# Switched LSTM on eight cores: another order of TensorE's work in a step

## The chip, the cores and the metric

The kernel runs on the eight NeuronCores of one Trainium2 chip. Each core has a matrix engine (TensorE; PE for its matmuls, PEld for its weight loads), a vector engine (VectorE, DVE), a scalar engine (ScalarE, ACT), GpSimd (POOL), and SyncE (SP), which issues the DMAs here. The engines run independently and wait for each other on semaphores; each takes its own instructions in program order. Every core runs the convolution over all 32 sequences, for the batch norm, and the rest for 4 of them; no core sends anything to another. The metric is device time in microseconds of the slowest core.

## The reference

An audio tower: a convolution with ReLU and batch norm, an attention block, and a switched LSTM, the last two added to what comes in. What the change touches is the LSTM. It has four cells (modules) with weights of their own; at each of the 496 positions one is chosen per sequence by an argmax over logits that are made of h, c and x, and only its gates count:

```python
def step(carry, x_t):
    h, c = carry
    sel_in = jnp.concatenate([h, c, x_t], axis=-1)
    logits = sel_in @ W_sel.T + b_sel
    onehot = jax.nn.one_hot(jnp.argmax(logits, axis=-1), Sx, dtype=x_t.dtype)
    g_all = jnp.einsum('bi,sgi->bsg', x_t, W_ih) + jnp.einsum('bh,sgh->bsg', h, W_hh) + b_ih + b_hh
    g = jnp.einsum('bsg,bs->bg', g_all, onehot)
    h2, c2 = _lstm_activate(g, c)      # sigmoid(f) * c + sigmoid(i) * tanh(g), sigmoid(o) * tanh(c2)
    return ((h2, c2), h2)
```

h and c have 128 elements a sequence, the inputs are fp32, and the four gates of a module have 512 columns. Each step needs the h of the step before.

## The kernel before, in words

Convolution, attention and the second layer norm take the first part of the program and are not changed. The LSTM part follows, 496 steps one after the other (t), in groups of four; the position in the group is tt = t % 4.

All four modules are computed, and the right one is picked afterwards. The state hs is the stationary side of a matmul: its columns are the (step, sequence, half) slots of the group so far, 8 for one step, so a matmul at position tt loads 8 * (tt + 1) columns, 8 to 32. The weights wh of a module move through. Module s writes rows 32s to 32s + 31 of a PSUM bank, so that the four modules use four separate 32-column strips of the array. The 128 hidden elements are cut into two halves, so a bank holds 64 columns for each gate. Three pairs of banks, one pair member for even and one for odd groups, hold the gates: g_ig (i and g, 128 columns), g_lf (4 logits and f, 68 columns) and g_o (64 columns). `state_part` (L1003) makes eight calls for each of them, `c_logits` (L1010) adds the part of the logits that c makes, `x_part` (L977) and `bias_part` (L970, a bf16 matmul with a 128-column stationary side) add x and bias for a whole group ahead of time; `prepare` spreads these over the four steps of the group before. An fp32 matmul call shows as two loads and two matmuls in the trace, a bf16 one as one of each.

In a step, ScalarE first takes the logits (over, L1076, whose sum behind tells how many modules lie behind), then the tanh of f (tf, L1077), of i and g (tig, L1080) and of o (to, L1084); sigmoids are made of tanhs, with halved weights. VectorE makes the selection matrix (sel, L1103), vv = (tf + 1) * c rows (L1109), uu = (tig_i + 1) * tig_g (L1114) and c2 = uu + vv (L1119, for the next step's rows). TensorE then picks and turns: `turn` (L1016) multiplies vv, uu and to, 128 rows of (module, slot), by the columns of sel, which leaves the chosen module's values with the hidden elements on the partitions, 64 rows at a time. The turns of vv and uu add up to the chosen c, the turn of to is the chosen o; both lie in free columns of g_lf and g_o. ScalarE takes the tanh of the chosen c (tc, L1087) and copies c (cs, L1088); VectorE writes h (hs, L1122).

vv needs the old c on the rows of all modules. That is the copy cr (L1065): one matmul of c2 with the whole of sel, 128 columns wide, into a bank of its own. VectorE waits for it ahead of vv (s_crep).

Nothing plans the order: it is the order in which the program is written, for each engine. TensorE's in a step is: logits of c, f with logits, i and g, o (L1003 three times), then the x and bias parts for the next group, the turns of vv, uu and o, and the copy of c.

## Time and profile before

| | us |
|---|---|
| median of 2 timed runs | 1604.74 (1604.4 to 1605.08) |
| the profiled execution, its own time | 1559.74 |
| its span, on the slowest core (5) | 1557.8 |
| spans of the other seven cores | 1528.3 to 1553.1 |
| first to last write of h, core 5 | 323.76 to 1555.25 |
| TensorE busy, core 5 | 1486.1 (95%) |
| VectorE busy, core 5 | 635.4 (41%) |
| ScalarE busy, core 5 | 689.7 (44%) |

The profile is of one execution, shown for its slowest core, with a span from the first to the last instruction; the times are of other executions without a profile. Matmuls overlap, and a group of matmuls of one kind is shown as one row with the time from its first start to its last end, so TensorE's busy share says when it had something in hand and not how fast it was. Ends of matmuls are modelled.
### The profile page before, as it was taken

The page shows a single profiled execution, that of the slowest core. Times are in us where ns is not written, and L with a number is a line of the kernel's source. Part 1 is how long each engine was busy: PE and PEld are TensorE (multiplying, and loading weights), DVE is VectorE, ACT ScalarE, POOL GpSimd, SP SyncE. Part 2 cuts the span into 40 slices and gives each one's busy share as a digit, 9 for nine tenths or more (in the row PEclk, how much of TensorE's full clock was granted, in tenths as well). Part 3 has the DMA queues.
Part 4 walks back from the last instruction along what each step waited for, and adds up shares of the span by engine and source line. Part 5 has one row for each costly group of instructions (what it writes and reads, how often), then busy time and mean ns, then how long its engine had stood idle before and what let it go on. Part 6 is the DMA issues. An engine that isn't in the chain of part 4 may idle for free.

```text
span 1557.8 us, 94726 instructions; the slowest of 8 cores (1528.3 to 1557.8 us)
## 1 busy us (share of the span) xinstructions
PE 1486.1 (95%) x43210; PEld 1196.2 (77%) x43210; DVE 635.4 (41%) x2783; ACT 689.7 (44%) x3750; POOL 66.6 (4%) x172
## 2 busy tenths in 40 slices
PE   8978999999999999999999999999999999999998
PEld 3335666678888888888888888888888888888887
DVE  1255467333333334334333444433433433433343
ACT  2253467634444444444433444444444444444444
POOL 4021111000000000000000000000000000000000
PEclk9995589899999999999988999999999999999999
DMA  9134122000000000000000000000000000000000
GB/s 225 66 40 40 27 29 29 1 4 4 7 5 6 4 6 4 6 5 6 5 6 4 6 5 6 5 7 4 6 4 7 4 6 5 6 4 7 5 5 7
DMA packets 13580, 24.47 MB, mean 16 GB/s; under 512 B 2284, under 2 KB 10620, under 8 KB 12924
## 3 DMA queue, kind: packets, MB, share of 16 engines
q1 hardware_dynamic: 13180, 18.40, 6.6%
q8 instruction: 340, 5.57, 1.5%
q14 instruction: 60, 0.49, 0.1%
HBM read 11.29 MB, written 1.02 MB: 8 GB/s over the span
## 4 chain that ended last, share of the span: by engine, by line
issue 74%; PE 5%; POOL 1%; POOLq 0%; DVE 0%; ACT 0%; DVEq 0%
PE g_ig L1003 1%; PE g_lf L1016 1%; PE cr L1065 1%; POOL ob L959 1%; PE g_lf L1003 1%; PE g_o L1003 0%; PE g_lf L1010 0%; PE fill L966 0%; PE g_ig L977 0%; PE g_o L1016 0%; PE g_o L977 0%; PE g_lf L977 0%; PE g_ig L970 0%; PE cr L1025 0%; POOLq L902 0%
## 5 line engine op out<-in xcount | busy, mean ns | idle before, releaser
L1003 PE MATMUL g_ig<-wh,hs 128*16 128x128 f32 (+3 forms) x7920 | 322.8, 276 | 0.8 <-issue 0.4
L1103 DVE TENSOR_SCALAR sel<-kc,behind 128x32 f32<-128x32 f32 x495 | 119.7, 242 | 441.9 <-ACT over L1076 441.9
L1076 ACT ACTIVATE over<-g_lf 128x4 f32<-128x4 f32 x495 | 86.3, 174 | 359.8 <-PE g_lf L1003 359.8
L1003 PE MATMUL g_o<-wh,hs 128*16 128x64 f32 (+3 forms) x7920 | 222.6, 221 | 12.0 <-issue 11.5
L1003 PE MATMUL g_lf<-wh,hs 128*16 128x68 f32 (+3 forms) x7920 | 220.0, 225 | 1.5 <-issue 0.7
L1065 PE MATMUL cr<-c,sel 128*128 128x64 f32 x988 | 217.1, 301 | 1.1 <-issue 1.0
L1003 PEld LDWEIGHTS g_ig<-wh,hs 128*16 128x16 f32 (+3 forms) x7920 | 204.6, 101 | 6.7 <-issue 4.6
L1087 ACT ACTIVATE tc<-g_lf 128x4 f32<-128x4 f32 x496 | 85.9, 173 | 277.8 <-PE g_lf L1016 277.8
L1003 PEld LDWEIGHTS g_o<-wh,hs 128*16 128x16 f32 (+3 forms) x7920 | 181.9, 101 | 19.6 <-issue 18.2
L1122 DVE SCALAR_TENSOR_TENSOR hs<-g_o,tc 128x4 f32<-128x4 f32 x496 | 80.8, 163 | 235.2 <-ACT tc L1087 229.1
L1016 PEld LDWEIGHTS g_lf<-sel,vv 128*64 128x64 f32 x1980 | 105.2, 136 | 80.3 <-issue 29.3
L1080 ACT ACTIVATE tig<-g_ig 128x128 f32<-128x128 f32 x496 | 138.2, 279 | 46.7 <-PE g_ig L1003 12.6
L1065 PEld LDWEIGHTS cr<-c,sel 128*128 128x128 f32 x988 | 148.7, 189 | 10.2 <-issue 1.3
L1016 PE MATMUL g_lf<-sel,vv 128*64 128x4 f32 x1980 | 143.3, 208 | 12.6 <-issue 2.3
L1016 PE MATMUL g_lf<-sel,uu 128*64 128x4 f32 x1980 | 139.2, 206 | 3.6 <-issue 2.6
L1003 PEld LDWEIGHTS g_lf<-wh,hs 128*16 128x16 f32 (+3 forms) x7920 | 133.0, 100 | 5.2 <-issue 4.5
L1114 DVE SCALAR_TENSOR_TENSOR uu<-tig 128x64 f32<-128x64 f32 x496 | 112.0, 226 | 60.8 <-ACT tig L1080 21.6
L1016 PE MATMUL g_o<-sel,to 128*64 128x4 f32 x1980 | 134.1, 200 | 2.6 <-issue 2.5
L1084 ACT ACTIVATE to<-g_o 128x64 f32<-128x64 f32 x496 | 111.4, 225 | 21.2 <-PE g_o L1003 19.3
L1119 DVE TENSOR_TENSOR c<-uu,vv 128x64 f32<-128x64 f32 x494 | 111.1, 225 | 17.0
L1010 PE MATMUL g_lf<-wc,cs 128*16 128x4 f32 (+3 forms) x3960 | 115.8, 175 | 1.0 <-issue 0.9
L721 DVE TENSOR_REDUCE nm<-s 124x1 f32<-124x496 f32 x128 | 86.0, 674 | 62.2 <-PE s L580 61.2
(151 smaller groups left out, 2048.3 us busy)
## 6 DMA issues: line engine op xcount, KB each, us to landing
X<-x_dram SPq DMA_DIRECT2D x31, 250.0 KB, 11.0
q_stack<-parts SPq DMA_DIRECT2D x24, 124.0 KB, 4.7
k_stack<-parts SPq DMA_DIRECT2D x24, 124.0 KB, 7.2
wx<-w_ih_dram SPq DMA_DIRECT2D x1, 1040.0 KB
wh<-w_hh_dram SPq DMA_DIRECT2D x1, 1040.0 KB
out_dram<-ob SPq DMA_DIRECT2D x15, 64.0 KB, 1.6
kc<-consts_dram SPq DMA_DIRECT2D x1, 338.0 KB, 17.7
aw<-attn_w_dram SPq DMA_DIRECT2D x1, 256.0 KB, 17.6
```

Source lines behind the costliest of these rows:

```text
L721: nc.vector.tensor_reduce(nm[h % 2][:, k:k + 1], s_bank[k % 2][0:CH, 0:T], AX, ALU.max, negate=True).then_inc(s_max, 1)
L1003: last = nc.tensor.matmul(bank[32 * s:32 * s + m, 0:n], hs[:, at:at + m], wh[:, s, half, cols], start=False, stop=True, skip_group_check=True)
L1010: nc.tensor.matmul(g_lf[t // GROUP % 2][32 * s:32 * s + m, 0:S], cs[:, at:at + m], wc[:, s, :], start=False, stop=False, skip_group_check= ...
L1016: last = nc.tensor.matmul(bank[HF * half:HF * (half + 1), :], stat[:, :], which[:, half:ROW:2], start=False, stop=True, skip_group_check=True)
L1065: nc.tensor.matmul(cr[:, 0:HF], picked[:, :], (c2 if t else uu)[:, :], start=True, stop=True).then_inc(s_crep, 1)
L1076: nc.scalar.activation(over[:, :], lf[:, 0:S], ACT.Relu, accum_out=behind[:, :]).then_inc(s_m, 1)
L1080: nc.scalar.activation(tig[:, :], ig[:, 0:2 * HF], ACT.Tanh).then_inc(s_tig, 1)
L1084: nc.scalar.activation(to[:, :], o[:, 0:HF], ACT.Tanh).then_inc(s_to, 1)
L1087: nc.scalar.activation(tc[:, :], chosen_c(t), ACT.Tanh).then_inc(s_hin, 1)
L1103: nc.vector.tensor_scalar(sel[tt][:, :].rearrange("p (s w) -> p s w", s=S)[:, :, ROW * nxt:ROW * (nxt + 1)], const(K_PICK)[:, ROW * tt:ROW ...
L1114: nc.vector.scalar_tensor_tensor(uu[:, :], tig[:, 0:HF], 1.0, tig[:, HF:2 * HF], ALU.add, ALU.mult).then_inc(s_u, 1)
L1119: nc.vector.tensor_tensor(c2[:, :], uu[:, :], vv[:, :], ALU.add).then_inc(s_c2, 1)
```

## The change

Four things move, all in the LSTM part:

- The copy of c to rows is issued one step later and behind the state matmuls of i and g: `c_to_rows(t - 1)` in step t. What vv reads in a step is now made in that step.
- The state matmuls of the output gate come behind the copy and wait for the tanh of f. f and o share a bank now, g_lfo (4 + 64 + 64 columns), and TensorE may write to it again only when ScalarE has read f.
- The x parts for the next group (i with g, 128 columns, and logits with f and o, now one part of 132 columns instead of 68 and 64) are issued in four pieces of four calls: one piece in front of the turns and one behind them at positions 1 and 2. The bias parts, two instead of three, come last in the step at position 0.
- The chosen c and o get banks of their own (hc, ho), and their turns begin with start=True instead of adding to cleared columns.

```diff
@@ -912,8 +912,8 @@
...
-            g_ig, g_lf, g_o = ([ps(f"{n}{i}", on=p) for i in range(2)] for n in ("g_ig", "g_lf", "g_o"))
-            cr, fill = ps("cr", on=p), ps("fill", on=p)
+            g_ig, g_lfo = ([ps(f"{n}{i}", on=p) for i in range(2)] for n in ("g_ig", "g_lfo"))
+            hc, ho, cr, fill = (ps(n, on=p) for n in ("chosen_c", "chosen_o", "cr", "fill"))
@@ -931,13 +931,6 @@
...
-            def chosen_c(t):
-                at = HF + S + B * (t % GROUP)
-                return g_lf[t // GROUP % 2][:, at:at + B]
-
-            def chosen_o(t):
-                return g_o[t // GROUP % 2][:, HF + B * (t % GROUP):HF + B * (t % GROUP + 1)]
-
@@ -979,43 +972,43 @@
...
                 def prepare(k, stage):
-                    ig, lf, o = g_ig[k % 2], g_lf[k % 2], g_o[k % 2]
                     if stage == 0:
-                        bias_part(ig, IG)
-                        bias_part(lf, LF)
-                        bias_part(o, O)
-                        x_part(ig, IG, k, 0)
-                    if stage == 1:
-                        x_part(ig, IG, k, 1)
-                        x_part(lf, LF, k, 0)
-                    if stage == 2:
-                        x_part(lf, LF, k, 1)
-                        x_part(o, O, k, 0)
-                    if stage == 3:
-                        x_part(o, O, k, 1)
-
-
-                def state_part(bank, t, cols):
+                        bias_part(g_ig[k % 2], IG)
+                        bias_part(g_lfo[k % 2], LFO)
+                    elif stage < 3:
+                        x_part(g_ig[k % 2], IG, k, stage - 1)
+                    else:
+                        x_part(g_lfo[k % 2], LFO, k, stage - 3)
+
...
+                def state_part(bank, first, t, cols):
                     n, m = cols.stop - cols.start, ROW * (t % GROUP + 1)
                     for half in range(2):
...
-                            last = nc.tensor.matmul(bank[32 * s:32 * s + m, 0:n], hs[:, at:at + m], wh[:, s, half, cols],
+                            last = nc.tensor.matmul(bank[32 * s:32 * s + m, first:first + n], hs[:, at:at + m], wh[:, s, half, cols],
...
-                def turn(bank, stat, which):
+                def turn(bank, stat, which, start=True, stop=True):
                     for half in range(2):
-                        last = nc.tensor.matmul(bank[HF * half:HF * (half + 1), :], stat[:, :], which[:, half:ROW:2],
-                                                start=False, stop=True, skip_group_check=True)
+                        last = nc.tensor.matmul(bank[HF * half:HF * (half + 1), 0:B], stat[:, :], which[:, half:ROW:2],
+                                                start=start, stop=stop, skip_group_check=True)
                     return last
+
+                def picked(t):
+                    return sel[t % GROUP] if t else const(K_SEL0)
+
+                def c_to_rows(t):
+                    at_least(pe, s_c2, t)
+                    nc.tensor.matmul(cr[:, 0:HF], picked(t)[:, :], (c2 if t else uu)[:, :], start=True, stop=True).then_inc(s_crep, 1)
 
                 pe.wait_ge(s_sc, SCALED)
                 pe.wait_ge(s_bz, BIAS_STEPS)
@@ -1025,68 +1018,67 @@
...
-                for stage in range(GROUP):
+                for stage in range(5):
                     prepare(0, stage)
...
-                    ig, lf, o = g_ig[k % 2], g_lf[k % 2], g_o[k % 2]
+                    ig, lfo = g_ig[k % 2], g_lfo[k % 2]
                     if t:
 
                         pe.wait_ge(s_cc, t)
                         c_logits(t)
 
                         pe.wait_ge(s_h, t)
-                        state_part(lf, t, LF).then_inc(s_f, 1)
-                        state_part(ig, t, IG).then_inc(s_ig, 1)
-                        state_part(o, t, O).then_inc(s_o, 1)
+                        state_part(lfo, 0, t, LF).then_inc(s_f, 1)
+                        state_part(ig, 0, t, IG).then_inc(s_ig, 1)
+                        c_to_rows(t - 1)
+
+                        pe.wait_ge(s_tf, t)
+                        state_part(lfo, S + HF, t, O).then_inc(s_o, 1)
+                        if k + 1 < GROUPS and tt in (1, 2):
+                            prepare(k + 1, 2 * tt - 1)
                     else:
                         nc.tensor.matmul(cr[:, 0:HF], hs[:, 0:C], hs[:, 0:HF], start=True, stop=True).then_inc(s_ig, 1)
-                    if k + 1 < GROUPS:
-                        prepare(k + 1, tt)
 
                     nxt = (tt + 1) % GROUP
-                    picked = sel[tt] if t else const(K_SEL0)
-                    which = picked[:, ROW * nxt:ROW * (nxt + 1)]
+                    which = picked(t)[:, ROW * nxt:ROW * (nxt + 1)]
 
                     if t:
                         pe.wait_ge(s_sel, t)
                         pe.wait_ge(s_v, t)
-                        turn(chosen_c(t), vv, which)
+                        turn(hc, vv, which, stop=False)
 
                     pe.wait_ge(s_u, t + 1)
-                    turn(chosen_c(t), uu, which).then_inc(s_hc, 1)
+                    turn(hc, uu, which, start=t == 0).then_inc(s_hc, 1)
 
                     pe.wait_ge(s_to, t + 1)
-                    turn(chosen_o(t), to, which).then_inc(s_hin, 1)
-                    if t + 1 < T:
-                        if t:
-
-                            pe.wait_ge(s_c2, t)
-                        nc.tensor.matmul(cr[:, 0:HF], picked[:, :], (c2 if t else uu)[:, :], start=True, stop=True).then_inc(s_crep, 1)
+                    turn(ho, to, which).then_inc(s_hin, 1)
+                    if k + 1 < GROUPS and tt < 3:
+                        prepare(k + 1, 2 * tt)
 
...
                         act.wait_ge(s_o, t)
-                    nc.scalar.activation(to[:, :], o[:, 0:HF], ACT.Tanh).then_inc(s_to, 1)
+                    nc.scalar.activation(to[:, :], lfo[:, S + HF:S + 2 * HF], ACT.Tanh).then_inc(s_to, 1)
...
-                    nc.scalar.activation(tc[:, :], chosen_c(t), ACT.Tanh).then_inc(s_hin, 1)
+                    nc.scalar.activation(tc[:, :], hc[:, 0:B], ACT.Tanh).then_inc(s_hin, 1)
...
-                    nc.vector.scalar_tensor_tensor(seq_slots(hs, t + 1, 1)[:, 0, :], chosen_o(t), 0.5, tc[:, :], ALU.add, ALU.mult).then_inc(s_h, 1)
+                    nc.vector.scalar_tensor_tensor(seq_slots(hs, t + 1, 1)[:, 0, :], ho[:, 0:B], 0.5, tc[:, :], ALU.add, ALU.mult).then_inc(s_h, 1)
```

TensorE, a step at position 2 of its group, before (the state is 24 columns wide; kc, sel, wx, wh, wc are constants, selection and weights; xN is the number of matmul calls):

```order
L1010 MATMUL g_lf<-wc,cs 24x4 x4
L1003 MATMUL g_lf<-wh,hs 24x68 x8
L1003 MATMUL g_ig<-wh,hs 24x128 x8
L1003 MATMUL g_o<-wh,hs 24x64 x8
L977 MATMUL g_lf<-wx,xz 32x68 x4
L977 MATMUL g_o<-wx,xz 32x64 x4
L1016 MATMUL g_lf<-sel,vv 64x4 x2
L1016 MATMUL g_lf<-sel,uu 64x4 x2
L1016 MATMUL g_o<-sel,to 64x4 x2
```

and in the changed kernel:

```order
L996 MATMUL g_lfo<-wc,cs 24x4 x4
L989 MATMUL g_lfo<-wh,hs 24x68 x8
L989 MATMUL g_ig<-wh,hs 24x128 x8
L1011 MATMUL cr<-c,sel 128x64
L989 MATMUL g_lfo<-wh,hs 24x64 x8
L970 MATMUL g_lfo<-wx,xz 32x132 x4
L1002 MATMUL chosen_c<-sel,vv 64x4 x2
L1002 MATMUL chosen_c<-sel,uu 64x4 x2
L1002 MATMUL chosen_o<-sel,to 64x4 x2
L970 MATMUL g_lfo<-wx,xz 32x132 x4
```

The copy cr went from the end of the step to a place between i with g and the output gate, the output gate (64 columns of g_lfo) stands behind it, and of two x parts one stands ahead of the turns and one behind.

TensorE, a step at position 0 and the first rows of the next, before:

```order
L1010 MATMUL g_lf<-wc,cs 8x4 x4
L1003 MATMUL g_lf<-wh,hs 8x68 x8
L1003 MATMUL g_ig<-wh,hs 8x128 x8
L1003 MATMUL g_o<-wh,hs 8x64 x8
L970 MATMUL g_ig<-bp,place 128x128
L970 MATMUL g_lf<-bp,place 128x68
L970 MATMUL g_o<-bp,place 128x64
L977 MATMUL g_ig<-wx,xz 32x128 x4
L1016 MATMUL g_lf<-sel,vv 64x4 x2
L1016 MATMUL g_lf<-sel,uu 64x4 x2
L1016 MATMUL g_o<-sel,to 64x4 x2
L1065 MATMUL cr<-c,sel 128x64
```

and in the changed kernel, the same step:

```order
L996 MATMUL g_lfo<-wc,cs 8x4 x4
L989 MATMUL g_lfo<-wh,hs 8x68 x8
L989 MATMUL g_ig<-wh,hs 8x128 x8
L1011 MATMUL cr<-c,sel 128x64
L989 MATMUL g_lfo<-wh,hs 8x64 x8
L1002 MATMUL chosen_c<-sel,vv 64x4 x2
L1002 MATMUL chosen_c<-sel,uu 64x4 x2
L1002 MATMUL chosen_o<-sel,to 64x4 x2
L963 MATMUL g_ig<-bp,place 128x128
L963 MATMUL g_lfo<-bp,place 128x132
```

Three bias calls and four x calls stood between the output gate and the turns; now nothing stands there, two bias calls follow the turns, and the copy is ahead of the output gate as in every step.

## Rows read from the trace of the kernel before

**Rows 1.** The page: part 1 (busy us, share, instructions), part 3 (packets, MB, share).
```profile
PE 1486.1 (95%) x43210; PEld 1196.2 (77%) x43210; DVE 635.4 (41%) x2783; ACT 689.7 (44%) x3750; POOL 66.6 (4%) x172
...
q8 instruction: 340, 5.57, 1.5%
```

**Rows 2.** Busy time, first to last write of h: window, length, engines, granted clock, DMA.
```profile
323.76:1555.25 1231.49, 1188.98 (x40912) 1027.55 (x40911) 484.94 (x2474) 532.88 (x3466) 9.03 (x15) 0.99 0.02 5
```

**Rows 3.** Timeline, a step at position 3: start us, us, engine, instructions, idle before.
```profile
1405.77 0.16 DVE L1122 SCALAR_TENSOR_TENSOR hs<-g_o,tc 128x4 f32<-128x4 f32 x1 [0.70 <-ACT tc L1087]
...
1406.26 0.62 PE L1003 MATMUL g_ig<-wh,hs 128*32 128x128 f32 x16
...
1406.60 0.35 PEld L1003 LDWEIGHTS g_o<-wh,hs 128*32 128x32 f32 x16
1406.68 0.22 ACT L1077 ACTIVATE tf<-g_lf 128x64 f32<-128x64 f32 x1
1406.70 0.41 PE L1003 MATMUL g_o<-wh,hs 128*32 128x64 f32 x16
1406.81 0.24 DVE L1103 TENSOR_SCALAR sel<-kc,behind 128x32 f32<-128x32 f32 x1 [0.88 <-ACT over L1076]
...
1406.95 0.28 ACT L1080 ACTIVATE tig<-g_ig 128x128 f32<-128x128 f32 x1
1406.96 0.21 DVE L1109 SCALAR_TENSOR_TENSOR vv<-tf,cr 128x64 f32<-128x64 f32 x1
...
1407.26 0.23 DVE L1114 SCALAR_TENSOR_TENSOR uu<-tig 128x64 f32<-128x64 f32 x1
...
1407.54 0.20 PEld L1016 LDWEIGHTS g_lf<-sel,uu 128*64 128x64 f32 x4
...
1407.68 0.26 PE L1016 MATMUL g_o<-sel,to 128*64 128x4 f32 x4
...
1407.88 0.43 PE L1065 MATMUL cr<-c,sel 128*128 128x64 f32 x2
...
1408.08 0.16 DVE L1122 SCALAR_TENSOR_TENSOR hs<-g_o,tc 128x4 f32<-128x4 f32 x1 [0.33 <-ACT tc L1087]
1408.24 0.12 PEld L1010 LDWEIGHTS g_lf<-wc,cs 128*8 128x8 f32 x8
```

**Rows 4.** Timeline, a step at position 0.
```profile
1418.23 0.16 DVE L1122 SCALAR_TENSOR_TENSOR hs<-g_o,tc 128x4 f32<-128x4 f32 x1 [0.33 <-ACT tc L1087]
...
1418.68 0.62 PE L1003 MATMUL g_ig<-wh,hs 128*8 128x128 f32 x16
...
1419.12 0.41 PE L1003 MATMUL g_o<-wh,hs 128*8 128x64 f32 x16
...
1419.46 0.10 PEld L970 LDWEIGHTS g_ig<-bp,place 72*128 72x128 bf16 x1
...
1419.68 0.43 PE L977 MATMUL g_ig<-wx,xz 128*32 128x128 f32 x8
...
1420.04 0.20 PEld L1016 LDWEIGHTS g_lf<-sel,vv 128*64 128x64 f32 x4 [0.20 <-issue]
...
1420.15 0.20 PEld L1016 LDWEIGHTS g_lf<-sel,uu 128*64 128x64 f32 x4
...
1420.70 0.16 DVE L1122 SCALAR_TENSOR_TENSOR hs<-g_o,tc 128x4 f32<-128x4 f32 x1 [0.53 <-ACT tc L1087]
```

**Rows 5.** Timeline of VectorE over two steps, positions 1 and 2.
```profile
1430.65 0.16 DVE L1122 SCALAR_TENSOR_TENSOR hs<-g_o,tc 128x4 f32<-128x4 f32 x1 [0.54 <-ACT tc L1087]
...
1435.22 0.16 DVE L1122 SCALAR_TENSOR_TENSOR hs<-g_o,tc 128x4 f32<-128x4 f32 x1 [0.33 <-ACT tc L1087]
```

**Rows 6.** Busy time of a stretch at the lower clock.
```profile
806.96:830.86 23.90, 23.90 (x505) 19.93 (x504) 5.96 (x31) 6.98 (x44) 0.00 (x0) 0.50 0.01 3
```

**Rows 7.** Busy time between two gaps, and the timeline's row behind the second.
```profile
1401.35:1405.03 3.68, 3.31 (x128) 2.96 (x127) 1.76 (x9) 1.67 (x11) 0.00 (x0) 1.00 0.02 4
...
1405.10 0.23 PEld L1016 LDWEIGHTS g_lf<-sel,vv 128*64 128x64 f32 x4 [0.61 <-issue]
```

More of the change, by code:

```diff
@@ L36 @@
 IG, LOGITS, LF = slice(0, 2 * HF), slice(2 * HF, 2 * HF + S), slice(2 * HF, 3 * HF + S)
-F, O, FO = slice(2 * HF + S, 3 * HF + S), slice(3 * HF + S, 4 * HF + S), slice(2 * HF + S, 4 * HF + S)
+O, FO, LFO = slice(3 * HF + S, 4 * HF + S), slice(2 * HF + S, 4 * HF + S), slice(2 * HF, 4 * HF + S)
 GATES = 4 * HF + S
@@ L1071, in _ @@
                     k = t // GROUP
-                    ig, lf, o = g_ig[k % 2], g_lf[k % 2], g_o[k % 2]
+                    ig, lfo = g_ig[k % 2], g_lfo[k % 2]
                     if t:
                         act.wait_ge(s_f, t)
-                        nc.scalar.activation(over[:, :], lf[:, 0:S], ACT.Relu, accum_out=behind[:, :]).then_inc(s_m, 1)
-                        nc.scalar.activation(tf[:, :], lf[:, S:S + HF], ACT.Tanh).then_inc(s_tf, 1)
+                        nc.scalar.activation(over[:, :], lfo[:, 0:S], ACT.Relu, accum_out=behind[:, :]).then_inc(s_m, 1)
+                        nc.scalar.activation(tf[:, :], lfo[:, S:S + HF], ACT.Tanh).then_inc(s_tf, 1)
                     act.wait_ge(s_ig, t + 1)
```

4 lines of the change are left out of this document (2 added, 2 removed).

## Prediction

> **What bounds the kernel now.** I read the page first, then the mean of a step, then the timeline of single steps, where alone a limit of 10 ns shows. The page says that TensorE is busy for 95% of the span [rows 1]. That share decides nothing here, because its matmuls overlap: what matters is which engine ends the wait for h in each step. The LSTM runs from the first write of h to the last in 1231.49 us [rows 2]; these are 495 steps, so one takes 2.488 us on average.
>
> The timeline of a step at position 3 of its group [rows 3] shows the chain, h to h in 2.31 us. The i and g matmuls end at 1406.88 (1406.26 + 0.62). Their tanh starts 0.07 later and ends at 1407.23, uu follows at 1407.26 and ends at 1407.49, the turn of uu loads 0.05 later at 1407.54, and 0.54 after that load the next h starts, at 1408.08. Beside this chain lie vv (done at 1407.17, 0.09 before uu begins), the output gate's matmuls, and the copy of c to rows, cr. The copy runs from 1407.88 to 1408.31, after the turns and while tanh(c) and h are made, and so costs about nothing today: the load for the next state matmuls would have to wait for h anyway.
>
> At position 0 the step takes 2.47 us [rows 4]: there bias and x parts stand between the gates and the turns, vv's turn loads only at 1420.04 and uu's 0.11 behind it. TensorE's order holds this step. Positions 1 and 2 take 4.57 us together [rows 5]. An undisturbed group of four is thus 2.47 + 4.57 + 2.31 = 9.35 us, and 123.75 groups would be 1157 us. The stage takes 74 us more.
>
> Two things make up the 74. A stretch of 23.90 us ran at a granted clock of 0.50 [rows 6], the lower level, 1.2 GHz; its 31 VectorE instructions are 6.2 steps, which at 2.34 would have taken 14.5 us, so it cost 9.4. The rest, some 65 us, I give to TensorE's instruction stream. Between two gaps that no semaphore explains, 1401.35 to 1405.03, lie 128 matmuls and 127 loads, and the second gap is 0.61 us [rows 7]; of the 21 places from 1396 to 1474 us that lie 256 instructions apart, semaphore waits counted, fifteen show such a gap. The page has 340 instruction packets of 16 KB beside 86,420 matmuls and loads [rows 1], one for 254. The stage's 81,823 [rows 2] make 320 such places, so 65 us is 0.20 us for each.
>
> **The change, part by part.**
>
> *The copy of c moves behind the i and g matmuls.* This is the large term. Two rows give its price. First, a matmul batch of another width does not overlap the one before. The bias load (128 columns wide, after 32-wide state matmuls) starts at 1419.46, 0.07 before those matmuls end at 1419.53, and the 64-wide load of vv's turn starts 0.07 before the 32-wide x matmuls end at 1420.11 [rows 4]. So cr's load comes at 1406.88 - 0.07 = 1406.81. Second, cr takes 0.43, and the next load comes 0.36 after cr's start, 1408.24 against 1407.88 [rows 3]. So cr is ready at about 1407.25 and the next batch, now the output gate, loads at 1407.18.
>
> vv needs cr. With 0.06 for the semaphore (rows show 0.05 to 0.07 from engine to engine) it starts at 1407.31 instead of 1406.96. uu stands behind it on VectorE. vv itself started 0.15 after sel [rows 3], so uu starts 0.15 after vv at the earliest, 1407.46, and at the latest when vv has ended, 1407.53; before, it was 1407.26. I take 0.20 later, the end nearest to the row of sel and vv, and keep 0.27 for the range. The turn of uu moves with it to 1407.74, and h to 1408.28.
>
> Taken away from the end of the step, cr gives back little. In this step h ended at 1405.93 and the i and g matmuls began 0.33 later; at position 0 it is 0.29, from 1418.39 to 1418.68 [rows 4]. I credit 0.03 at position 3 and 0.02 for positions 1 and 2 together, with nothing to 0.05 a step as bounds.
>
> *The output gate goes behind the forget tanh and behind cr.* The wait on the tanh costs nothing: it ends at 1406.90 and TensorE is in cr until 1407.18. But the 16 matmuls now run from 1407.18 to about 1407.61 (0.41 as before and 0.02 for a first batch whose load nothing covers), so the output tanh starts at 1407.68, ends 0.22 later at 1407.90, and its turn loads at 1407.95, 0.03 before its matmuls, which take 0.26. That brings the chosen o to VectorE at 1408.29, level with tanh(c). If vv cost less than I say, this second path would still hold the step at 1408.29.
>
> *x parts half before the turns.* At positions 1 and 2 eight x matmuls stand between the output gate and vv's turn. Sixteen of 128 columns take 0.44 to issue (1406.26 to 1406.70), so the sixteen 64-column gate matmuls issue in 0.22 and eight of 128 columns in 0.22. They start at 1407.43, end at 1407.83, vv's turn loads 0.07 earlier at 1407.76, and uu's turn 0.11 later [rows 4], at 1407.87. That is 0.13 behind the 1407.74 above. The other half, behind the turns, fits: from the o turn to the next h there are about 0.5 us, eight matmuls and the change of width need some 0.4. Bias at the end of position 0 is smaller still. I cost both at nothing; without that cover they would cost 0.05 to 0.1 in three of four steps.
>
> *Position 0 loses its x and bias in front of the turns.* That frees the wait that makes it 2.47 today, and the copy takes it back: h to h becomes position 3's sum with matmuls that begin 0.03 earlier, 2.48.
>
> *Fewer instructions.* f and o share one x part and one bias: 158 matmul calls per group instead of 167, or 5% fewer blocks of 256, 302 instead of 320. Shared or apart, the columns streamed are the same.
>
> **The sum.** Position 0: 2.48 for 2.47, +0.01. Positions 1 and 2: 0.20 + 0.13 each, less 0.02, +0.64. Position 3: 0.21 - 0.03, +0.18. Together +0.83 us a group, and over 123.75 groups +103 us. The bounds are +0.70 (vv picked up sooner, all credit at the head) and +0.97 (uu only after vv's end), +87 and +120.
>
> Against it stand the 65 us of gaps. In front of the output gate TensorE now waits about half a microsecond in cr and its changes of width, where instructions can queue up, so a gap that falls into the gate and x matmuls, where the 0.61 was, should be partly covered. Nothing in the trace prices this. Bounds are 0.20 each as now (302 x 0.20 = 60, 5 us less) and none at all (65 less). I take half, 0.10, since the covered places are about half of a step's instructions: 30 us, 35 less. By the Trainium skill, Runtime: NRT & Kernel Launch, section Instruction fetch mechanics, crossing a 16 KiB block of 256 instructions is mostly hidden; the trace agrees on the 256 and not on the hiding, and by that rule the sum would be +103 with nothing to gain back.
>
> So +68 us. On the profiled execution's own 1559.74 that is 1628. The timed runs stand 45 us above that execution, at 1604.74, and nothing shown tells why; I carry the difference over and predict 1604.7 + 68 = **1673 us**, 4% slower.
>
> **Rivals.**
> *Faster: cr's weights load under the i and g matmuls.* Then cr follows them at 1406.70 with no change-of-width gap, is ready about 1407.03, and vv is out of uu's way; the point is 1407.05, from where a later cr moves uu. Positions 1 to 3 keep their time, position 0 drops to 2.28: -0.22 a group, -27 us, and with 5 to 35 us of gaps saved 1543 to 1573. For it speaks that within one width loads do run ahead: those of the output gate begin at 1406.60, 0.28 before the i and g matmuls end [rows 3]. Against it: at both changes in rows 4 the load waits to 0.07 before the end. The Trainium skill, TensorE: Matmul & The Clock Gate, Part 2, says that loads are pulled ahead of matmuls in flight; by that rule this rival holds, and the trace agrees only between batches of one width. Chance 0.05.
>
> *No change: nearly all gaps vanish and the shift is at its low end.* 87 - 65 = +22, 1627. For it: TensorE waits more everywhere. Against: gaps as long as 0.61 exceed most waits. Chance 0.11.
>
> *Slower still: the gaps stay and the clock falls more often.* 103 - 5 = +98, and three more stretches like that of rows 6 add 28: 1731. For it: the same matmuls are spread over longer steps. Against: one such stretch in the whole stage. Chance 0.15.
>
> The forecast keeps 0.69. About 2% is what a measurement of this kernel tells from no change, 1573 to 1637. The range goes from the low shift with most gaps gone (+87 - 55, 1637) to the high shift with gaps as now (+120 - 5, 1720). Slower by over 2%: 0.69 + 0.15 = 0.84; within 2%: 0.11; faster: 0.05.
>
> **What the new profile would show.** vv waits for the cr matmul and uu starts 0.15 to 0.22 behind vv; cr's load 0.07 before the i and g matmuls end; undisturbed steps near 2.48, 2.61, 2.61 and 2.49 by position; uu's turn held by x at positions 1 and 2; shorter gaps at every 256th instruction. I am wrong if vv still starts before tanh of i and g ends, if position 0 falls below 2.4, or if the gaps stay at 0.20.

## The result and the profile after

Timed beside each other, the changed kernel takes 1665.91 us (median of 11 runs) and the kernel before 1576.81 (median of 10): ratio 1.0548, 95% interval 1.0486 to 1.0609. The ratio is over executions in the faster of the program's two states, the medians over all of them. The profiled execution of the changed kernel took 1674.52 us, before 1559.74. The two runs of before that stand ahead of the prediction, 1604.4 and 1605.08, were at the upper end of what it does: in later comparisons its median was 1558.73 (19 runs) and 1564.04 (11).

The page of the changed kernel, slowest core (7): part 1, the slices of the granted clock, part 3, and from part 5 the group of vv (busy, mean ns | idle before it and its releaser), beside [rows 1]:

```profile
PE 1587.3 (95%) x41102; PEld 1144.4 (68%) x41102; DVE 639.4 (38%) x2783; ACT 711.4 (43%) x3750; POOL 66.7 (4%) x172
...
PEclk9985599799799999999999998897979999999998
...
q8 instruction: 323, 5.29, 1.3%
...
L1101 DVE SCALAR_TENSOR_TENSOR vv<-tf,cr 128x64 f32<-128x64 f32 x495 | 109.4, 221 | 179.4 <-PE cr L1011 179.4
```

TensorE is as "busy" as before, and the bound has moved all the same: vv now waits 179 us for the copy to rows, 0.36 a step, which it did not before. There are 17 instruction packets fewer, and slices at 0.7 and 0.8 in the granted clock of the LSTM stage, which begins at slice 8.

Busy time from the first to the last write of h, and in three stretches at the lower clock (us, engines PE, PEld, DVE, ACT, POOL, granted clock, DMA), beside [rows 2, 6]:

```profile
323.23:1670.15 1346.92, 1290.71 (x38832) 976.30 (x38830) 488.94 (x2474) 554.72 (x3466) 9.06 (x15) 0.94 0.02 5
...
1031.70:1055.59 23.89, 23.76 (x474) 17.73 (x466) 5.76 (x29) 6.48 (x40) 0.00 (x0) 0.50 0.01 3
1123.86:1147.75 23.89, 23.76 (x474) 17.73 (x466) 5.76 (x29) 6.48 (x40) 0.00 (x0) 0.50 0.01 2
1318.42:1325.25 6.83, 6.83 (x148) 5.19 (x144) 1.54 (x8) 1.78 (x11) 0.00 (x0) 0.50 0.01 2
```

The stage grew from 1231.49 to 1346.92 us on the slowest cores, and has a mean clock of 0.94. There are 10 to 16 stretches at 0.50 on a core, 34 to 154 us in all; before it was 0 to 4 of them, 0 to 34 us. The profiled execution is no exception in this: its mean granted clock over the eight cores is 0.946, that of all executions of the changed kernel 0.938 to 0.951, and of the kernel before, in the later comparisons of ten executions or more, 0.953 to 0.970.

Timeline of the changed kernel (start, us, engine, instructions, idle before), a step at position 3, then rows of positions 0 to 2, beside [rows 3 to 5]:

```profile
1400.55 0.16 DVE L1114 SCALAR_TENSOR_TENSOR hs<-chosen_o,tc 128x4 f32<-128x4 f32 x1 [0.44 <-ACT tc L1079]
...
1401.03 0.62 PE L989 MATMUL g_ig<-wh,hs 128*32 128x128 f32 x16
...
1401.58 0.30 PEld L1011 LDWEIGHTS cr<-c,sel 128*128 128x128 f32 x2 [0.20 <-issue]
1401.58 0.43 PE L1011 MATMUL cr<-c,sel 128*128 128x64 f32 x2
1401.72 0.28 ACT L1072 ACTIVATE tig<-g_ig 128x128 f32<-128x128 f32 x1
1401.95 0.27 PEld L989 LDWEIGHTS g_lfo<-wh,hs 128*32 128x32 f32 x16
...
1402.13 0.22 DVE L1101 SCALAR_TENSOR_TENSOR vv<-tf,cr 128x64 f32<-128x64 f32 x1 [0.30 <-PE cr L1011]
1402.27 0.22 DVE L1106 SCALAR_TENSOR_TENSOR uu<-tig 128x64 f32<-128x64 f32 x1
...
1402.46 0.23 PEld L1002 LDWEIGHTS chosen_c<-sel,vv 128*64 128x64 f32 x4 [0.25 <-issue]
...
1402.57 0.23 PEld L1002 LDWEIGHTS chosen_c<-sel,uu 128*64 128x64 f32 x4
...
1402.72 0.20 PEld L1002 LDWEIGHTS chosen_o<-sel,to 128*64 128x64 f32 x4
...
1403.14 0.16 DVE L1114 SCALAR_TENSOR_TENSOR hs<-chosen_o,tc 128x4 f32<-128x4 f32 x1 [0.40 <-ACT tc L1079]
...
1405.70 0.16 DVE L1114 SCALAR_TENSOR_TENSOR hs<-chosen_o,tc 128x4 f32<-128x4 f32 x1 [0.40 <-ACT tc L1079]
...
1407.32 0.40 PE L970 MATMUL g_ig<-wx,xz 128*32 128x128 f32 x8
...
1407.65 0.20 PEld L1002 LDWEIGHTS chosen_c<-sel,vv 128*64 128x64 f32 x4 [0.20 <-issue]
...
1408.31 0.16 DVE L1114 SCALAR_TENSOR_TENSOR hs<-chosen_o,tc 128x4 f32<-128x4 f32 x1 [0.43 <-ACT tc L1079]
...
1410.93 0.16 DVE L1114 SCALAR_TENSOR_TENSOR hs<-chosen_o,tc 128x4 f32<-128x4 f32 x1 [0.44 <-ACT tc L1079]
```

The copy's load comes 0.07 before the i and g matmuls end (1401.65), the gate's load 0.37 after the copy's, and vv only after the copy, though the forget tanh has long been there. uu's operand tig is ready at 1402.00; uu stands behind vv until 1402.27. Then the turns follow one behind the other. Steps take 2.59, 2.56, 2.61 and 2.62 us here.

For all kernels below I use four figures. The **clean sum** is the 10th percentile of h to h at each position, summed over the four, from steps at the full clock; the **mean sum** is the mean of the same steps; both are averaged over the eight cores. The difference is what gaps cost. Then come the LSTM stage, first to last write of h, and the us of it at a clock of 0.50.

| | steps at positions 0 to 3 | clean sum | mean sum | stage, mean of cores | at 0.50, by core |
|---|---|---|---|---|---|
| before | 2.47, 2.28, 2.29, 2.30 | 9.34 | 9.83 | 1219.4 | 0 to 34 |
| after | 2.56, 2.60, 2.62, 2.58 | 10.37 | 10.41 | 1315.3 | 34 to 154 |

With 123.75 groups the clean steps cost 1.03 x 123.75 = 127 us, the gaps give back (0.49 - 0.03) x 123.75 = 57, and steps at the lower clock cost 27.7 us on average where it was 3.6: 127 - 57 + 24 = 94 of the 95.9 by which the stage grew. The gaps were expected to halve and went altogether, and the clock fell, which was in a rival only. The experiments take these three terms one by one.

### The profile page after: what moved, and what is told of

Its sections match the earlier page's. It is cut to its first block, busy times and chain, and to the rows that moved or that the text cites. A ratio compares the mean times of both kernels' runs of the same rounds, so it can differ in the third digit from the quotient of the medians.

```text
span 1672.7 us, 90510 instructions; the slowest of 8 cores (1621.1 to 1672.7 us)
## 1 busy us (share of the span) xinstructions
PE 1587.3 (95%) x41102; PEld 1144.4 (68%) x41102; DVE 639.4 (38%) x2783; ACT 711.4 (43%) x3750; POOL 66.7 (4%) x172
## 4 chain that ended last, share of the span: by engine, by line
issue 75%; PE 5%; POOL 1%; ACT 0%; POOLq 0%; DVE 0%; DVEq 0%
PE g_lfo L989 1%; PE g_ig L989 1%; PE chosen_c L1002 1%; PE cr L1011 1%; POOL ob L952 1%; PE g_ig L970 0%; PE g_lfo L970 0%; PE g_lfo L996 0%; PE fill L959 0%; PE chosen_o L1002 0%; ACT tc L1079 0%; PE g_ig L963 0%; PE cr L1018 0%; ACT cs L1080 0%; PE g_lfo L963 0%
## 5 line engine op out<-in xcount | busy, mean ns | idle before, releaser
L989 PE MATMUL g_lfo<-wh,hs 128*16 128x68 f32 (+7 forms) x15840 | 442.0, 232 | 0.0
L989 PEld LDWEIGHTS g_lfo<-wh,hs 128*16 128x16 f32 (+3 forms) x15840 | 261.6, 102 | 37.1
L1076 ACT ACTIVATE to<-g_lfo 128x64 f32<-128x64 f32 x496 | 110.7, 223 | 237.2 <-PE g_lfo L989 237.2
L1002 PEld LDWEIGHTS chosen_c<-sel,vv 128*64 128x64 f32 x1980 | 108.4, 140 | 120.1 <-issue 120.1
L1101 DVE SCALAR_TENSOR_TENSOR vv<-tf,cr 128x64 f32<-128x64 f32 x495 | 109.4, 221 | 179.4 <-PE cr L1011 179.4
L1002 PE MATMUL chosen_c<-sel,vv 128*64 128x4 f32 x1980 | 144.6, 210 | 29.3
L1002 PE MATMUL chosen_c<-sel,uu 128*64 128x4 f32 x1980 | 140.8, 202 | 0.1
L996 PE MATMUL g_lfo<-wc,cs 128*16 128x4 f32 (+3 forms) x3960 | 114.7, 176 | 26.7 <-ACT cs L1080 26.2
L1002 PE MATMUL chosen_o<-sel,to 128*64 128x4 f32 x1980 | 139.4, 203 | 0.0
L1002 PEld LDWEIGHTS chosen_c<-sel,uu 128*64 128x64 f32 x1980 | 111.9, 144 | 0.7
```

The costliest lines, as they stand in the source:

```text
L989: last = nc.tensor.matmul(bank[32 * s:32 * s + m, first:first + n], hs[:, at:at + m], wh[:, s, half, cols], start=False, stop=True, skip_g ...
L996: nc.tensor.matmul(g_lfo[t // GROUP % 2][32 * s:32 * s + m, 0:S], cs[:, at:at + m], wc[:, s, :], start=False, stop=False, skip_group_check ...
L1002: last = nc.tensor.matmul(bank[HF * half:HF * (half + 1), 0:B], stat[:, :], which[:, half:ROW:2], start=start, stop=stop, skip_group_check ...
L1076: nc.scalar.activation(to[:, :], lfo[:, S + HF:S + 2 * HF], ACT.Tanh).then_inc(s_to, 1)
L1101: nc.vector.scalar_tensor_tensor(vv[:, :], tf[:, :], 1.0, cr[:, 0:HF], ALU.add, ALU.mult).then_inc(s_v, 1)
```

## The experiments

**The copy to rows: undone alone, and done alone.** copyback is the changed kernel with the copy back at the step's end:

```diff
                         state_part(ig, 0, t, IG).then_inc(s_ig, 1)
-                        c_to_rows(t - 1)
-
...
                     turn(ho, to, which).then_inc(s_hin, 1)
+                    if t + 1 < T:
+                        c_to_rows(t)
```

> The changed kernel with one thing undone: the copy of c to rows stands at the end of the step again, behind the turn of o. If the copy between the gates sets the step (theory), position 0 falls from 2.57 to about 2.30 us; positions 1 to 3 fall less, since bias and half of the x parts now follow the copy and hold up the next step's state matmuls by 0.1 to 0.3: about 2.48, 2.6 and 2.55. If the output gate behind the tanh or the x parts set it (rival), position 0 stays at 2.57. On the gaps at every 256th TensorE instruction: theory (the wait ahead of the gate let the queue fill) says that they come back, a mean step 0.05 to 0.1 above the undisturbed one; rival (5% fewer instructions made them vanish) says that they stay away.

1570.9 us (10 runs), ratio 1.0079 [1.0042, 1.0117]. VectorE's timeline of copyback, writes of h at positions 3, 0, 1, 2 and 3:

```profile
1397.09 0.16 DVE L1114 SCALAR_TENSOR_TENSOR hs<-chosen_o,tc 128x4 f32<-128x4 f32 x1 [0.33 <-ACT tc L1079]
...
1399.41 0.16 DVE L1114 SCALAR_TENSOR_TENSOR hs<-chosen_o,tc 128x4 f32<-128x4 f32 x1 [0.33 <-ACT tc L1079]
...
1401.94 0.16 DVE L1114 SCALAR_TENSOR_TENSOR hs<-chosen_o,tc 128x4 f32<-128x4 f32 x1 [0.42 <-ACT tc L1079]
...
1404.55 0.16 DVE L1114 SCALAR_TENSOR_TENSOR hs<-chosen_o,tc 128x4 f32<-128x4 f32 x1 [0.43 <-ACT tc L1079]
...
1407.07 0.16 DVE L1114 SCALAR_TENSOR_TENSOR hs<-chosen_o,tc 128x4 f32<-128x4 f32 x1 [0.33 <-ACT tc L1079]
```

2.32, 2.53, 2.61, 2.52; clean sum 9.97 against 10.37. With the copy back, 4.7 of the 5.5 points of loss are gone. They are not all the chain's: of the 79 us by which the stage is shorter than the changed kernel's, the clean steps make 0.40 x 123.75 = 50, and most of the rest are the stretches at 0.50, of which copyback's stage has none on any core. And the other moves are not free: the clean sum is still 0.63 above before's 9.34, at positions 1 to 3, and what hides most of that in the time is the 0.48 of gaps that went. What I did not foresee: the mean sum is 9.98, so the gaps stayed away with the copy gone from the middle. TensorE's waiting in the copy was not what hid them.

copyonly is the kernel before with the copy moved and nothing else:

```diff
                         state_part(ig, t, IG).then_inc(s_ig, 1)
+                        at_least(pe, s_c2, t - 1)
+                        nc.tensor.matmul(cr[:, 0:HF], (sel[(t - 1) % GROUP] if t > 1 else const(K_SEL0))[:, :], (c2 if t > 1 else uu)[:, :], start=True, stop=True).then_inc(s_crep, 1)
                         state_part(o, t, O).then_inc(s_o, 1)
...
-                        nc.tensor.matmul(cr[:, 0:HF], picked[:, :], (c2 if t else uu)[:, :], start=True, stop=True).then_inc(s_crep, 1)
```

> The kernel before with one part of the change alone: the copy of c to rows behind the i and g matmuls, one step later; gate, x and bias parts in their old places and banks. Theory: the output gate starts 0.30 after the i and g matmuls end, and all x and bias of the step follow it ahead of the turns, so about 2.95 at position 0, 2.75, 2.65 and 2.59 at positions 1 to 3, a span some 180 us above the kernel before. Rival (the copy is harmless): 2.47, 2.28, 2.29, 2.31 as before. Gaps: theory says that they vanish with as many instructions as before; the rival of the count says 0.2 us at each as before.

1686.53 us in one run; steps 2.95, 2.72, 2.63, 2.58, clean sum 10.88, mean 10.89. With the instruction count of before (340 packets) the gaps are gone as well, so fewer instructions are not the reason either. And though its steps are the longest of all, it spent 7 to 17 us of its stage at 0.50: longer steps alone do not bring the clock down as in the changed kernel.

**The waits ahead of vv and of its turn.** Positions 0 and 3 were 0.08 to 0.09 longer than the forecast. On the way to vv's turn two places have two waits in a row, one ahead of vv and one ahead of the turn; in waits their order is swapped, in the changed kernel:

```diff
-                        pe.wait_ge(s_sel, t)
                         pe.wait_ge(s_v, t)
+                        pe.wait_ge(s_sel, t)
...
-                        dve.wait_ge(s_tf, t)
                         dve.wait_ge(s_crep, t)
+                        dve.wait_ge(s_tf, t)
```

> The changed kernel with two pairs of waits in the other order: VectorE waits for the copied rows first and for the forget tanh second ahead of vv, TensorE for vv first and for sel second ahead of vv's turn. The theory for the 0.09 us by which positions 0 and 3 exceed the forecast is that the late one of two semaphores is waited for by an instruction of its own, which costs some 0.06 more at vv and again at its turn. If so, positions 0 and 3 fall by 0.07 (2.50 and 2.52; the turn of o then holds them), positions 1 and 2 stay at 2.61 and 2.62 under the x parts: about 17 us less, 1%. If the 0.09 lies in TensorE's own work (rival), nothing moves.

1613.58 us (4 runs), ratio 1.0284 [1.0189, 1.0378]. Timeline of waits, the step at position 3:

```profile
1433.93 0.30 PEld L1011 LDWEIGHTS cr<-c,sel 128*128 128x128 f32 x2 [0.20 <-issue]
...
1434.41 0.22 DVE L1101 SCALAR_TENSOR_TENSOR vv<-tf,cr 128x64 f32<-128x64 f32 x1 [0.23 <-PE cr L1011]
1434.55 0.22 DVE L1106 SCALAR_TENSOR_TENSOR uu<-tig 128x64 f32<-128x64 f32 x1
1434.68 0.20 PEld L1002 LDWEIGHTS chosen_c<-sel,vv 128*64 128x64 f32 x4
...
1434.82 0.20 PEld L1002 LDWEIGHTS chosen_c<-sel,uu 128*64 128x64 f32 x4
...
1435.41 0.16 DVE L1114 SCALAR_TENSOR_TENSOR hs<-chosen_o,tc 128x4 f32<-128x4 f32 x1 [0.39 <-PE chosen_o L1002]
```

vv starts 0.48 after the copy's load (0.55 in the changed kernel), its turn loads 0.27 after vv's start (0.33), uu's turn comes 0.10 sooner, and now the chosen o ends the step: 2.46, 2.60, 2.62, 2.50. Positions 0 and 3 fell by 0.10 and 0.08; positions 1 and 2, which x holds, did not move. The trace shows how two waits are issued: the one that is written second is an instruction of its own (EVENT_SEMAPHORE, L1100 on VectorE and L1048 on TensorE, one a step on each), and the first goes with the instruction that waits. In the changed kernel the one for the copy starts at 1402.06, 0.07 ahead of vv, and the one for vv at 1402.39, 0.07 ahead of the turn's load. In waits both were done long before, 0.36 ahead of vv and of the load. So the wait that ends last, written first, saved 0.07 ahead of vv and 0.06 ahead of its turn. The time fell by more than the steps did: the stage is 48 us shorter than the changed kernel's, of which the clean steps make 0.18 x 123.75 = 22, and most of the rest are stretches at 0.50, 10 to 21 us on a core in waits.

**The gaps: less work in the step, or less ahead of the turns.** spread is the kernel before with position 0 left to the bias, and x over positions 1 to 3:

```diff
                         bias_part(o, O)
-                        x_part(ig, IG, k, 0)
                     if stage == 1:
-                        x_part(ig, IG, k, 1)
+                        x_part(ig, IG, k, 0)
                         x_part(lf, LF, k, 0)
                     if stage == 2:
-                        x_part(lf, LF, k, 1)
+                        x_part(ig, IG, k, 1)
                         x_part(o, O, k, 0)
                     if stage == 3:
+                        x_part(lf, LF, k, 1)
```

> The kernel before with bias alone in front of the turns at position 0 and its x parts spread over positions 1 to 3 (i,g and f; i,g and o; f and o), the copy left at the end of the step. If TensorE's work in front of the turns is what makes position 0 long (theory), it falls from 2.47 to 2.29 and the others stay at 2.28 to 2.31, since 16 x matmuls fit in front of vv's turn: 22 us less, a ratio of 0.986. Rival: the gaps at every 256th instruction eat the gain, since position 3 is denser now, and the time does not move.

1556.6 us (10 runs), ratio 0.9990 [0.9946, 1.0034]. The clean sum fell as meant, 9.34 to 9.15, and the mean sum stayed, 9.83 to 9.76. VectorE's timeline of spread, position 0 to position 3:

```profile
1401.51 0.16 DVE L1122 SCALAR_TENSOR_TENSOR hs<-g_o,tc 128x4 f32<-128x4 f32 x1 [0.33 <-ACT tc L1087]
...
1403.79 0.16 DVE L1122 SCALAR_TENSOR_TENSOR hs<-g_o,tc 128x4 f32<-128x4 f32 x1 [0.34 <-ACT tc L1087]
...
1406.08 0.16 DVE L1122 SCALAR_TENSOR_TENSOR hs<-g_o,tc 128x4 f32<-128x4 f32 x1 [0.34 <-ACT tc L1087]
...
1409.04 0.16 DVE L1122 SCALAR_TENSOR_TENSOR hs<-g_o,tc 128x4 f32<-128x4 f32 x1 [0.99 <-ACT tc L1087]
```

Two steps of 2.28 and 2.29, and one of 2.96 with a gap in it. What the steps gained, the gaps took. That suggested another theory: **supply**. TensorE's instructions come no faster than one in some 14.6 ns, 3.7 us for 256 (an estimate: spread's 9.76 us over the 668 instructions that the expectations count for a group; the trace has 665); gaps appear where the undisturbed steps ask for them faster. The rival is a price for each 256th instruction, covered where TensorE waits ahead of the output gate.

gateonly puts only that wait into the kernel before:

```diff
                         state_part(ig, t, IG).then_inc(s_ig, 1)
+                        pe.wait_ge(s_tf, t)
                         state_part(o, t, O).then_inc(s_o, 1)
```

> The kernel before with one edit: the matmuls of the output gate wait for the forget tanh, copy and x stay where they were. Theory (supply): the gate's matmuls start about 0.15 later at positions 1 to 3, clean steps 2.49, 2.45, 2.45, 2.45, sum 9.8 to 9.9, which is what the 668 instructions of a group ask for at 14.6 to 14.7 ns each, so that most of the gaps at every 256th instruction vanish into it and the time stays within 1% of before. Rival (gaps are a fixed cost per 256 instructions): the gaps stay at 0.42 to 0.5 us in a group on top of 9.85, +60 us. Second rival (the wait costs nothing as the gate was never on the path): sum 9.34, all as before.

Clean sum 9.92, mean 10.00; by position 2.75, 2.49, 2.39, 2.30, so the wait costs most where bias and x follow it, and not evenly as I had it. The gaps shrank to 0.08 and the stage grew by 17 us. The single time, 1612.12, is that of a core whose first write of h came at 368 us (298 to 331 on the others), with 215 us at 0.50 before it (51 to 126 on the others); it says nothing of the edit.

extra is copyback with more instructions ahead of the gate's wait:

```diff
                         state_part(ig, 0, t, IG).then_inc(s_ig, 1)
+                        for _ in range(16):
+                            nc.tensor.matmul(fill[0:32, 0:4], busy[:, 0:32], busy[:, 0:4], start=True, stop=True)
                         pe.wait_ge(s_tf, t)
```

> The kernel copyback with 16 tiny matmul calls (32 instructions, four columns each) added to every step ahead of the gate's wait for the forget tanh; their output is used by nothing. 760 instructions in a group of four instead of 632. Theory (supply at 14.6 ns per instruction): a group can't take less than 11.1 us against copyback's 9.97, LSTM stage 1370 us against 1236, +130 us. Rival (a fixed cost at every 256th instruction, covered while TensorE waits ahead of the gate): the tiny calls take 0.1 to 0.2 us of the time in which the gate waits; the group stays at 10.0 to 10.1, at most +15 us.

1752.36 us; clean sum 10.51, mean 10.99, so the gaps are back (0.48) in spite of the wait. The sum came within 1% of the supply theory's 11.1. But the calls also lengthened the clean steps by 0.54, which neither theory had, so this run alone does not decide. The stage's further 27 us are stretches at 0.50, up to 151 us on a core.

nox leaves the x parts of every group but the first out of the kernel before, so that its result is not the reference's, and adds no wait:

```diff
                 def x_part(bank, cols, k, half):
+                    if k:
+                        return
```

> The kernel before without the x parts of every group but the first (that part of the sum is left out): 96 instructions of 668 fewer in a group of four, nothing else changed, no wait added, the output gate still ahead of nothing that waits. Theory (supply at 14.6 ns per instruction): 572 instructions ask for 8.35 us, the steps need more, so the gaps at every 256th instruction vanish: clean steps 2.35, 2.28, 2.29, 2.29, sum about 9.2, mean within 0.1 of it, LSTM stage about 1140 us against 1210 to 1231. Rival (each 256th instruction costs 0.18 to 0.22 unless a wait ahead of the gate covers it): 2.2 of them in a group, mean 0.40 to 0.49 above the clean sum, stage about 1195 us.

2036.23 us, and the reason is the clock. Busy time of nox over 1580 us of its stage, slowest core (the granted clock, 0.50, is the third number from the end):

```profile
420.00:2000.00 1580.00, 1580.00 (x32378) 1351.25 (x32366) 447.88 (x2288) 516.31 (x3203) 8.58 (x15) 0.50 0.01 4
```

It went to 0.50 within the first 126 us of the stage on every core and never came back. In the few dozen steps before, the clean sum was 9.14, with no gaps (0.04). In noxfill, which leaves the same x parts out of the sum, two matmuls of 512 columns that nothing uses stand where they stood:

```diff
-                        prepare(k + 1, tt)
+                        if tt == 0:
+                            for bank, cols in ((g_ig, IG), (g_lf, LF), (g_o, O)):
+                                bias_part(bank[(k + 1) % 2], cols)
+                        keep_clock(512)
+                        keep_clock(512)
```

> As nox (the x parts of all groups but the first are left out of the sum), but in the place of the x parts stand two bf16 matmuls of 512 columns a step whose output nothing uses: 588 instructions in a group of four instead of 668, TensorE's idle stretch filled about as long as x filled it. nox ran nearly all its stage at a granted clock of 0.50 and shows the theory's sum (9.14, mean 0.05 above it or less) only in the few dozen steps before the clock fell. Theory of the clock (it fell because TensorE had less to do): here it stays at 1.00 in all but a few us. Theory of the supply (14.6 ns per instruction, 8.6 us for 588): no gaps, mean within 0.1 of a clean sum of 9.15 to 9.45, stage 1135 to 1175 us. Rival (0.18 to 0.22 at each 256th instruction): mean 0.41 to 0.5 above the clean sum.

1547.91 us. The clock stayed (the stage of its slowest core):

```profile
321.90:1544.20 1222.30, 1220.66 (x35972) 919.09 (x35960) 485.08 (x2474) 531.97 (x3465) 9.42 (x16) 1.00 0.02 5
```

The fill was longer than x and held the turns: clean sum 9.87, above my 9.15 to 9.45. The mean sum is 9.88. No wait was added, places at every 256th instruction are there (301 packets), and the gaps are gone: the rival's 0.41 is refuted here. All kernels but nox by the time that 256 of their TensorE instructions take. Instructions are matmuls, weight loads and the one wait a step that is an instruction of its own:

| | instructions a group | clean, us for 256 | mean, us for 256 | gaps a group |
|---|---|---|---|---|
| spread | 665 | 3.52 | 3.76 | 0.61 |
| extra | 760 | 3.54 | 3.70 | 0.48 |
| before | 665 | 3.60 | 3.78 | 0.49 |
| slot (below) | 631 | 3.82 | 3.85 | 0.08 |
| gateonly | 665 | 3.82 | 3.85 | 0.08 |
| copyback | 632 | 4.04 | 4.05 | 0.01 |
| waits | 632 | 4.13 | 4.13 | 0.01 |
| copyonly | 665 | 4.19 | 4.19 | 0.01 |
| fill (below) | 638 | 4.16 | 4.18 | 0.03 |
| after | 632 | 4.20 | 4.22 | 0.03 |
| noxfill | 585 | 4.32 | 4.32 | 0.01 |

Three kernels whose clean steps ask for 256 instructions in 3.5 to 3.6 us end at 3.70 to 3.78; in the eight that take 3.8 us or more, gaps cost 0.08 a group at most. By the Trainium skill, Runtime: NRT & Kernel Launch, section Instruction fetch mechanics, the crossing of a 256-instruction block is mostly hidden. The runs agree from 3.8 us a block on, and not at 3.6, where 0.16 to 0.24 us a block showed. What makes the supply this slow is open: the 16 KB transfers themselves took 0.9 to 1.5 us in before's record, and were on average 3.79 us apart.

**The clock.** fill is the changed kernel with unused matmuls in idle stretches:

```diff
+                        if tt in (0, 3):
+                            nc.tensor.matmul(fill[0:32, 0:256], busy[:, 0:32], busy[:, 0:256], start=True, stop=True)
...
+                    if tt == 3:
+                        keep_clock(256)
```

> The changed kernel with matmuls whose output nothing uses, placed in idle stretches of TensorE: 256 columns ahead of the turns of c at positions 0 and 3, and 256 columns behind the turns of h at position 3. Theory (the granted clock falls to 0.50 in the changed kernel because TensorE does less work in a group of four than before): the stretches at 0.50 (34 to 158 us on a core in the changed kernel's profile) vanish or fall under 20 us, the clean steps stay at 2.56, 2.60, 2.63, 2.59, the time is 15 to 40 us below the changed kernel's, ratio to before 1.025 to 1.045. Rival (the clock falls for another reason): stretches stay as many, the time stays at 1.05 or rises by what the extra matmuls cost.

1627.89 us (4 runs) beside 1564.04 for before, a ratio of 1.041 without an interval. The slices of its granted clock, and its slowest core's stage:

```profile
PEclk9985568889999999999999999999999999999999
```
```profile
338.50:1625.70 1287.20, 1277.44 (x39177) 951.30 (x39166) 488.28 (x2474) 556.10 (x3465) 9.35 (x16) 1.00 0.02 5
```

The clean steps are the same to 0.01, the stretches went from 34 to 154 us on a core to 0 to 8 (the 158 of the expectation counts what lies behind the last write of h as well), and the stage from 1315 to 1289 us. So unused work in idle stretches holds the clock here. What makes it fall in the changed kernel in particular is open: copyonly was at 0.50 for 7 to 17 us only, with longer steps and much of the same waiting, waits for 10 to 21 us with the same matmuls in steps shorter by 0.18 a group, and copyback not at all. A lower clock of another kind stands in spread's trace: two of its cores had 0.81 for the same 162 us of the stage, beside 17 and 27 us at 0.50 (the others 3 to 17).

**A version that beats both.** slot is copyback with one x piece a step in the time in which the gate waits for the forget tanh, and the bias behind the copy of position 3:

```diff
                         state_part(ig, 0, t, IG).then_inc(s_ig, 1)
+                        if k + 1 < GROUPS:
+                            prepare(k + 1, tt + 1)
+
                         pe.wait_ge(s_tf, t)
...
-                        if k + 1 < GROUPS and tt in (1, 2):
-                            prepare(k + 1, 2 * tt - 1)
...
-                    if k + 1 < GROUPS and tt < 3:
-                        prepare(k + 1, 2 * tt)
+                    if k + 2 < GROUPS and tt == 3:
+                        prepare(k + 2, 0)
```

> The kernel copyback (the change with the copy of c at the step's end) with the x parts moved: one piece per step, between the i,g matmuls and the gate's wait, and the two bias calls for the group after next behind the copy of position 3. Theory (supply: TensorE's stream gives about 14.6 ns per instruction, 632 instructions in a group of four, so no less than 9.2 us; and x in front of the gate lies in time in which the gate waits for the forget tanh): steps of 2.33 at all four positions, one of them longer by 0.07 to 0.11 for the bias calls, sum 9.40 to 9.45 against copyback's 9.97, no or few gaps at every 256th instruction, 45 to 50 us less than copyback, about 0.97 of the kernel before. Rival (a fixed 0.2 us at every 256th instruction unless a wait covers it): x in front of the gate takes the wait away, gaps of 0.2 us come back, about 2.5 in a group, sum with them 9.9, no difference to copyback, 1.0 of before. Second rival (x delays the gate): the steps with x stay at 2.6, time as copyback or up to 20 us more.

1527.92 us (6 runs), ratio 0.9658 [0.9603, 0.9712], faster than before by 3.4%. Timeline of slot, a step at position 1:

```profile
1383.67 0.16 DVE L1117 SCALAR_TENSOR_TENSOR hs<-chosen_o,tc 128x4 f32<-128x4 f32 x1 [0.33 <-ACT tc L1082]
...
1384.17 0.62 PE L989 MATMUL g_ig<-wh,hs 128*16 128x128 f32 x16
1384.50 0.24 PEld L970 LDWEIGHTS g_ig<-wx,xz 128*32 128x32 f32 x8
...
1384.85 0.24 PEld L989 LDWEIGHTS g_lfo<-wh,hs 128*16 128x16 f32 x16
...
1385.17 0.23 DVE L1109 SCALAR_TENSOR_TENSOR uu<-tig 128x64 f32<-128x64 f32 x1
...
1385.45 0.20 PEld L1002 LDWEIGHTS chosen_c<-sel,uu 128*64 128x64 f32 x4
...
1385.99 0.16 DVE L1117 SCALAR_TENSOR_TENSOR hs<-chosen_o,tc 128x4 f32<-128x4 f32 x1 [0.33 <-ACT tc L1082]
```

The x weights load 0.29 before the i and g matmuls end, in strips of 32 columns like those, and the gate follows at 1384.85. Steps take 2.44, 2.31, 2.33, 2.34, clean sum 9.42, mean 9.50, stage 1177 us. The longer step, at position 0, follows the bias. slot keeps the shared x parts and the gate behind the tanh, and is without the copy's move and the x parts ahead of the turns. Beside copyback, 1.0079, the new place of x and bias is worth 4 points.

## Why the prediction held, and where not

- **The time**, 1673 us against 1665.91, lies in the range, and the sign is right. That it comes this near is luck: the sum of +68 us was too low, as the stage grew by 96 (mean of the cores) and the median by 89, and it was added to a time that was too high, as before's two shown runs stand 28 us above its median of ten. Of the 45 us that were carried over, 17 are left beside that median.
- **The copy** was right in its mechanism and nearly in its times: load 0.07 before the end of i and g, gate load 0.37 after it (0.37 said), uu 0.14 behind vv (0.15 said). The state matmuls of position 0 that the prediction calls 32 wide are 8 wide in [rows 4]; what they share with the x parts is the strip of 32 columns. copyback shows the copy's price in steps: 0.40 a group, most of it at position 0 (2.56 for 2.33), where no x parts stand ahead of the turns.
- **x in front of the turns** at positions 1 and 2 was right: 2.60 and 2.62 for 2.61, and waits left both unmoved. x and bias behind the turns cost nothing that shows in the changed kernel.
- **Positions 0 and 3** are the mis-sized term: 2.48 and 2.49 said, 2.56 and 2.58 measured, nearly all of the 0.20 a group (25 us) by which the clean steps grew more than said. The step that failed is the 0.05 to 0.07 from engine to engine, taken from rows with one wait; vv started 0.12 behind the copy's matmuls (1402.01) and its turn 0.11 behind vv, each with a second wait in front that is an instruction of its own. Swapping the order gave 0.18 back. The clean steps' upper bound of +0.97 a group was passed by 0.06.
- **The gaps** are a step that failed: half of them, 35 us, were to go, since places are covered where TensorE waits in the copy. All went, 57 us, and they stayed away in copyback, where that cover is gone, and in noxfill, without any added wait. What the gaps go with, in all the kernels of the table, is the time that a block of 256 takes.
- **The clock** is the step that was left out of the sum: 24 us on the mean core, and 60 on the slowest of the profile. "One such stretch in the whole stage" was one core's count, which left out three more of 3.4 us on that core, and no evidence for a kernel with TensorE's work at other places. Why the clock falls there stays open. The rival with gaps as now and a lower clock was right in its second half only.
- Of the three misses +25 (steps) and +24 (clock) stand against -22 (gaps): +27 were missing from the +68.

## What to carry to other kernels

Here a small matmul of another width in the middle of a chain cost its time and two changes of width, and then what stood in order behind its consumer; at the end of a step, under other engines' work, it was free (i and g began 0.33 and 0.29 behind h at positions 3 and 0, and 0.32 and 0.30 with the copy gone from there). Where a wait has to be added, look first for work of the same width that fits into it: the same x parts cost 0.10 a step or more ahead of the turns (waits: 2.60 and 2.62 beside 2.46 and 2.50) and next to nothing ahead of the gate (slot: 2.31 to 2.34). Where an instruction has two waits, write the one that ends last first. Before making steps shorter, count what 256 instructions of the engine take, and before taking its work away, look at the granted clock of every core.

## What was not expected of the hardware

- TensorE took no 256 instructions in less than 3.70 us on average, in three kernels whose undisturbed steps asked for 3.52 to 3.60; from 3.8 on gaps all but vanish.
- Without the x parts (96 of 665 instructions a group) the granted clock was 0.50 for 1519 to 1707 us of the stage on every core; with unused matmuls in their place for 0 to 7.
- Of two waits ahead of one instruction, the one written second is an instruction of its own; the one that ends last, written first, gave 0.07 us on VectorE and 0.06 on TensorE.
